# Routed experts in two halves: interleaving GpSimd's output sends with the last row sends

## The diff under test

GpSimd's row sends are cut into groups of four tiles. The first half's eight groups and the first four of the second half (its first choices) go as before. The last four groups (the second half's second choices) are sent in turn with the outputs of quads 0 to 3: outputs of quad 0, group 12, outputs of quad 1, group 13, and so on. Outputs of the other 16 quads follow in a loop. No send is added or dropped.

```diff
-            def send_rows(n, quarter):
-                at = slice(quarter * TILES // QUARTERS, (quarter + 1) * TILES // QUARTERS)
-                if n:
-                    pool.wait_ge(rows_sent[quarter], TILES // QUARTERS * 16)
+            QT2 = TILES // QUARTERS
+
+            def send_rows(half, group):
+                n, first_tile = group * TPC // HT, half * HT + group * TPC % HT
+                quarter, at = first_tile // QT2, slice(first_tile, first_tile + QT2)
+                pool.wait_ge(slots_ready, n + 1)
+                if n and first_tile % QT2 == 0:
                     pool.tensor_scalar(z[:, at, DM], z[:, at, DM], float(TOKENS), None, ALU.add).then_inc(id_moved, 1)
                     pool.tensor_copy(z[:, at, DM + 1], weight[:, 1, at]).then_inc(id_moved, 1)
                     pool.wait_ge(id_moved, 2 * quarter + 2)
-                for t in range(at.start, at.stop):
+                for t in range(first_tile, first_tile + TPC):
                     pool.indirect_dma_start(rows_in, bass.IndirectOffsetOnAxis(ap=slot[:, n, t:t + 1], axis=0),
                                             z[:, t, :], None).then_inc(rows_sent[quarter], 16)
-                    if t % TPC == TPC - 1:
-                        pool.wait_ge(rows_sent[quarter], (n * TILES // QUARTERS + t - at.start + 1) * 16)
-
-            for half in range(2):
-                for n in range(2):
-                    pool.wait_ge(slots_ready, n + 1)
-                    for quarter in (2 * half, 2 * half + 1):
-                        send_rows(n, quarter)
+                pool.wait_ge(rows_sent[quarter], (n * QT2 + first_tile % QT2 + TPC) * 16)
...
-            with pool.Fori(0, QUADS // 4) as j:
+            GROUPS = 2 * HT // TPC
+            for group in range(GROUPS):
+                send_rows(0, group)
+            for group in range(GROUPS - 4):
+                send_rows(1, group)
+            for r in range(4):
+                send_outs((0, r))
+                send_rows(1, GROUPS - 4 + r)
+            with pool.Fori(0, QUADS // 4 - 1) as j:
                 for r in range(4):
-                    send_outs((j, r))
-            for q in range(QUADS // 4 * 4, QUADS):
-                send_outs(of_four(q))
+                    send_outs((j + 1, r))
```

## The program it belongs to

```python
probs = jax.nn.softmax(xn @ gate_w.T, axis=-1)
tk_probs, tk_idx = jax.lax.top_k(probs, TOP_K)
tk_probs = tk_probs / (jnp.sum(tk_probs, axis=-1, keepdims=True) + EPS)
onehot = tk_idx[..., None] == jnp.arange(NUM_EXPERTS)[None, None, :]
w = jnp.sum(tk_probs[..., None] * onehot.astype(tk_probs.dtype), axis=1)
out = _swiglu(xf, sWg, sWu, sWd)
for e in range(NUM_EXPERTS):
    out = out + w[:, e:e + 1] * _swiglu(xf, Wg[e], Wu[e], Wd[e])
```

## The kernel as it stood

| | |
|---|---|
| time, median of 3 runs | 1334.57 us (1333.86 to 1334.84) |
| the profiled execution's own time | 1334.97 us |
| its span | 1333.2 us |
| granted TensorE clock, mean | 0.915 |
| TensorE busy | 1114.4 us (84%) |
| VectorE busy | 798.2 us (60%) |
| ScalarE busy | 616.6 us (46%) |
| GpSimd busy | 380.3 us (29%) |
| L477, row sends | 64, 64.8 us busy, 1013 ns each |
| L494, output sends | 80, 81.1 us busy, 1014 ns each |

### Its profile

One profiled execution on the slowest core, in us unless ns is written; L12 is line 12 of the kernel. 1 busy time (PEld: TensorE's weight loads), 2 busy tenths in 40 slices (PEclk: granted clock), 3 DMA queues, 4 the chain that ended last, 5 costly groups with the idle time before them and its releaser, 6 DMA issues. The chain is left out here.

```text
span 1333.2 us, 28277 instructions
## 1 busy us (share of the span) xinstructions
PE 1114.4 (84%) x9260; PEld 664.6 (50%) x9261; DVE 798.2 (60%) x1528; ACT 616.6 (46%) x1098; POOL 380.3 (29%) x504
## 2 busy tenths in 40 slices
PE   5588568776866999998969999999987599999696
PEld 2355457775442555554643555555544255555342
DVE  8743123342555888863477666666655588886344
ACT  4521123332332656663226566655544266656364
POOL 2254554454131444446003000000000144444102
PEclk9688779998986999998979999999988599999798
DMA  9578523440462332235000000000017133332002
GB/s 298 175 236 266 152 76 100 133 120 29 152 203 64 89 95 82 87 71 167 4 0 1 0 0 0 0 0 0 0 63 229 56 87 86 91 89 62 1 0 63
DMA packets 164846, 114.37 MB, mean 86 GB/s; under 512 B 16532, under 2 KB 157598, under 8 KB 164786
## 3 DMA queue, kind: packets, MB, share of 16 engines
q1 hardware_dynamic: 160178, 104.67, 26.4%
q0 software_dynamic: 4608, 8.93, 1.9%
HBM read 72.85 MB, written 37.55 MB: 83 GB/s over the span
## 5 line engine op out<-in xcount | busy, mean ns | idle before, releaser
L1647 DVE TENSOR_REDUCE at_mx<-banks 128x12 f32<-128x1536 f32 x128 | 225.2, 1759 | 83.0 <-PE banks L1515 80.3
L1631 ACT ACTIVATE at_p<-banks 128x512 f32<-128x512 f32 x384 | 213.9, 593 | 79.4 <-PE banks L1524 78.8
L1479 POOL TENSOR_SCALAR_AFFINE_SELECT at_p<-at_p 128x512 f32<-128x512 f32 x256 | 162.1, 634 | 255.5 <-ACT at_p L1631 252.0
L1524 PE MATMUL banks<-at_qbl,at_kst 128*128 128x512 f16 x384 | 129.7, 390 | 16.7 <-ACT at_p L1631 15.0
L494 POOL DMA_INDIRECT expert_outs<-ex_x_lo,rows_back_to x80 | 81.1, 1014 | 80.8 <-ACT ex_x_lo L608 59.1
L1470 POOL COPY at_va<-v_all 128x256 f32 (+1 forms) x32 | 12.7, 397 | 312.3 <-PEq L1498 312.3
L1069 DVE TENSOR_TENSOR ex_h_sb<-ex_sg,banks 128x512 f32<-128x512 f32 x56 | 38.0, 687 | 104.1 <-ACT ex_sg L560 44.8
L1883 PE MATMUL banks<-f_h_hi,w_lo_h 128*128 128x512 f16 x256 | 97.0, 379 | 0.0
L1881 PE MATMUL banks<-f_h_hi,w_hi_h 128*128 128x512 f16 x256 | 97.0, 379 | 0.0
L1882 PE MATMUL banks<-f_h_lo,w_hi_h 128*128 128x512 f16 x256 | 97.0, 379 | 0.0
L1534 PE MATMUL banks<-at_p,at_va 128*32 128x256 f32 x1024 | 85.5, 394 | 7.4 <-POOL at_p L1479 2.2
(11 more groups left out here) (394 smaller groups left out, 2339.5 us busy)
## 6 DMA issues: line engine op xcount, KB each, us to landing
xnT<-kernel_padded SPq DMA_DIRECT2D x8, 1024.0 KB
at_qst<-at_q_stacked SPq DMA_DIRECT2D x32, 256.0 KB, 3.0
at_ksc<-at_k_stacked SPq DMA_DIRECT2D x32, 256.0 KB, 3.3
at_kst<-at_k_stacked SPq DMA_DIRECT2D x32, 256.0 KB, 2.8
at_qbl<-at_q_stacked SPq DMA_DIRECT2D x128, 64.0 KB, 1.9
expert_rows<-ex_h_sb SPq DMA_DIRECT2D x1, 5760.0 KB, 17.5
gate_up_then_rows<-expert_rows SPq DMA_DIRECT2D x20, 260.0 KB
ssm_powers<-kernel_padded SPq DMA_DIRECT2D x4, 1024.0 KB
```

Source lines behind the costliest of these rows:

```text
L1479: pool.affine_select(out=blk, in_=blk, compare_op=ALU.is_ge, fill=0.0, base=0, pattern=[[0, 4], [1, P]], channel_multiplier=-1).then_inc(p ...
L1524: pe.matmul(o, kst[m][:, g, kt * P:kt * P + P], qbl[m][:, g, :, qt * P:qt * P + P], start=True, stop=True).then_inc(t_mm, 1)
L1631: act.activation(dst, k.ps[:, T_B[(g * 3 + n) % 2], :].rearrange("p (j q) -> p j q", j=4), ACT.Exp, scale=scale).then_inc(p_ready, 1)
L1647: dve.tensor_reduce(mx[:, :, g * 4:g * 4 + 4].rearrange("p n j -> p j n"), k.ps[:, 0:4, 0:3 * P].rearrange("p j (n t) -> p j n t", t=P), A ...
```

## A guess before measuring

GpSimd's sends bound quads 4 to 8, TensorE's pace the rest: 168.3 + 4 x 5.2 + 28.0 = 217.1, plus 8.0 gives quad 8 at 225.1 against 224.80, net +0.3 us; predicted 1334.8 us, range 1331.0 to 1338.5.

## On the chip

Change in run time: +0.86%.

The kernel became slower: 1349.11 us (median; 1342.23 to 1351.15) against 1334.98 us for the kernel before on the same chip. The ratio of the two, as measured on that chip, is 1.0086, 95% interval [1.0064, 1.0108], that is 11.5 us with an interval of 8.5 to 14.4 us (the medians by themselves lie 14.1 us apart). The profiled execution took 1347.88 us, span 1345.7 us, granted clock 0.909.

The account below looks back on a forecast made before the run.

Parts of the forecast that it names:

- GpSimd's schedule: GpSimd in layer 0's routed half: first output batch at about 168.3 after 18 us idle, quad 4's batch at 217.1.
- Quad 4 no longer held: Layer 0's routed half: quad 4 no longer waits for the late first output batch and is unpacked 5 us earlier.
- From output batch to unpacking, 8.0 us: Layer 0's routed half: quad 8 can be unpacked 8.0 us after quad 4's output batch starts at 217.1, at 225.1.
- "Net of nothing" at quad 8: Quads 4 to 7 come earlier, quad 8 gives it back: 225.1 against 224.80 before, a net of +0.3 us.
- After quad 8 a shift only: From quad 8, TensorE's some 8 us a quad is slower than GpSimd's 5.2; the rest of the program only shifts.
- The rival that was named: Row groups behind output traffic wait near 4.8 us for landing, not about 1.6: some 13 us, 1347; slower by over 0.2%: 0.17.

## Looking back

### Why the prediction was wrong

The forecast was no change, 1334.8 us in a range of 1331.0 to 1338.5; the kernel took 1349.1. The main cause is that the new order leaves GpSimd's indirect sends without a pause in series of eight, and that such series slow the issue of instructions on TensorE, ScalarE and VectorE: quads 5 to 8 were unpacked 13.0 to 13.5 us after the output batches that they need had started, and 6.1 to 6.6 us once pauses cut the series into fours. At quad 8 that is 6.9 us, and quad 8 came 6.4 us later than before.

**GpSimd's schedule: right.** The forecast had its first output batch start at about 168.3 and that of quad 4, after the four row groups in between, at 217.1. They started at 167.7 and 217.8. The idle time while it waited for quad 0's outputs was 19.2 us (forecast: 18).

**Quad 4 no longer held: right in kind.** It was unpacked at 182.7 instead of 186.5, 3.8 us earlier against 5 expected. A first series of eight sends, 167.7 to 178.2, had already slowed TensorE ahead of it (gaps of up to 1.7 us between 172.6 and 179.2).

**From output batch to unpacking, 8.0 us: this step failed.** The forecast took the 8.0 us that the kernel before shows once, at the head of a series of sends, and put quad 8 at 225.1. It was unpacked at 231.2, 13.5 us after its batch began, and quads 5, 6 and 7 likewise (13.4, 13.5, 13.0). The new order joins each output batch to a row group without a pause, so GpSimd sends five series of eight between 167.7 and 228.4. During the later part of such a series TensorE's matmuls came 0.7 to 1.4 us apart, alone or in twos and threes, instead of 0.06, and the next quad moved on only some 3 us after the series had ended (series ends 190.4, 203.2, 215.3, 228.4; unpackings 193.9, 206.2, 218.4, 231.2). With a pause put between batch and row group in the changed kernel, TensorE's idle gaps of this kind between 170 and 230 us fell from 16.6 to 3.5 us in sum, and for quad 8 the 13.5 us became 6.6. So the unbroken series kept quad 8 back by some 6.9 us (13.46 - 6.55). This does not add up from quad to quad, as GpSimd's own schedule sets when the next one may go. The reverse holds too: with pauses taken out of the old order's last row sends, so that they went in eights, quad 2 was unpacked at 175.3 instead of 165.1.

**"Net of nothing" at quad 8: the GpSimd half of the sum holds, the baseline had the same fault.** With the 6.6 us from start to unpacking that the paused kernel shows, the new order's GpSimd would allow quad 8 at an estimated 224.3 (217.78 + 6.55). That is within a microsecond of the forecast's 225.1 and no later than the 224.8 of the kernel before. The 6.9 us on top make the 231.2 measured. But 224.8 was itself a slowed figure: the kernel before sent 12 times without a pause from 178.5 to 194.0 and had its own slow issue from 188.2 to 195.8. With pauses in its first four output batches it unpacked quad 8 at 218.7, though another series of eight still ran until 216.4. The new order with its pauses had quad 8 at 229.7, 11.0 us later, because GpSimd stands idle for quad 0's outputs and then works through rows, outputs and the pauses in line. So with less slow issue in both, the new order is behind at quad 8 by an estimated 5 us or so (224.3 against 218.7, with 0.9 us between the two executions at quad 0 already); the forecast did not see this, as it compared with 224.8.

**After quad 8 a shift only: nearly right.** Quad 8 came 6.4 us later, quad 9, behind the fifth series, 8.1 us, and layer 0 ended 7.8 us later. The measured ratio of 1.0086 [1.0064, 1.0108] is 11.5 us, 8.5 to 14.4 us. The profiled execution has 4.7 us more behind layer 0 (983.7 against 979.0). Four further variants of the two kernels, with the same code behind layer 0, had 981.9 to 985.1 there, so the one profile of the kernel before is the shortest of six. Whether that is chance or belongs to the kernel is open, and so some 4 of the 11.5 us are not explained. A gain of 6.0 us in layer 0, from the pauses in the old order, was likewise lost behind it (985.1 us) and did not show in the time (ratio 0.999 [0.9972, 1.0007]).

**The rival that was named** was longer landings of row groups, 1347 us by its account. The time is near it by luck, as the mechanism is another: GpSimd's idle time after each row group was 2.2 to 2.5 us, not 4.8.

What couples the engines is not settled. The transfers' volume does not account for it: the DMA engines were busy 0.29 of the stretch from 180 to 232 us, against 0.27 before. It is not a late landing of the outputs: the outputs that quads 5 to 8 wait for had moved their last bytes 5.9 to 7.8 us ahead of the unpacking. Nor do the traces show the engines waiting for their code: a fetch that they waited for would have to move before the issue recovers, and no instruction queue moved anything from 187 to 209 us, while the issue was slow twice. The Trainium skill, "Runtime: NRT & Kernel Launch", section "Instruction fetch mechanics", says that each engine's instructions are refilled in blocks of 16 KiB (256 instructions), which its sequencer fetches by a DMA queue of its own. The trace agrees on the size (one instruction queue moved 34 packets, 0.56 MB), and not one of them moved in the kernel before between 186 and 209 us, around the slow issue of 188.2 to 195.8. No run here shows what the engines did wait for.

### What to carry to other kernels

Merging two streams on GpSimd can take away the pauses that each had, and then it slows the other engines as well: look at the new order for back-to-back series of GpSimd's indirect sends, and at the other engines' "issue" and "remote" idle time during the series that the old order already has. A wait for landing after every four sends costs GpSimd some 1.6 us (four of them put the batch of quad 4 at 56.6 us after the first one instead of 50.1). Where another engine's work is what the kernel waits for, it can pay: one such pause near the end of the layer, in the old order, took 0.4% off the time (1330.25 against 1335.84 us, ratio 0.996 [0.9937, 0.9983]). Four pauses earlier in the layer brought no gain that the time shows. A latency read from the head of a series doesn't hold for its end, and a baseline that holds a stall can hide the cost of a change of order.

### What the runs showed of the hardware that was not expected

A series of eight or more indirect sends of GpSimd (1.26 to 1.29 us from start to start, 0.30 us of it idle) slowed TensorE, ScalarE and VectorE alike. TensorE's matmuls without a wait between them went from 0.06 us apart to about 0.7 us and more. ScalarE began a copy at 174.69 whose inputs were there by 170.3, with the old order's last row sends in eights (163.3 to 173.2). VectorE, in the kernel before, began its last gated product at 326.34, though the last input was there at 322.6 and the sends ended at 324.9. Row sends and output sends did it alike.

It is a matter of degree. Series of four with a pause of 2 us or more behind them left less, but not nothing: in the kernel before, TensorE had one gap of 1.1 us just behind every second series (the matmuls at 216.10 and 232.24, behind sends that ended at 215.2 and 231.4).

TensorE's granted clock in 180 to 232 us was 0.76 in the changed kernel against 0.90 before. In the changed kernel the matmuls at 189.05 and after, in the midst of slow issue, took 0.31 us, that of the 1.2 GHz level, instead of 0.22 us. What the lower clock cost by itself is not separated here.
